# One transformer block on one core: the order of every engine's work drawn anew, waits split per half, gate and up as one 1408-column product

## The chip, the core and the metric

The kernel runs on one core of a Trainium2 chip. The core has five engines that each work through their own list of instructions in order and wait for each other by semaphores: TensorE (PE; its weight loads are shown apart as PEld), VectorE (DVE), ScalarE (ACT), GpSimd (POOL) and SyncE (SP), which here only issues DMAs. The metric is the device time of one launch in microseconds (us).

## What is computed

The block has adaptive layer norms, a linear attention with 16 heads, and a feed-forward network whose inputs and weights are rounded to blocks of 16 on an FP4 grid. Input x is 8 batches of 512 tokens by 256 channels; the feed-forward width is 704.

```
h   = layernorm(x) * (1 + ca) + sa                  # ca, sa, ga ... from silu(c) @ wmod, per batch
q, k, v = split(h @ w_qkv.T + b_qkv)                # 16 heads of 16
q   = softmax over a head's 16 channels / 4;  k = softmax over the 512 tokens
x   = x + ga * ((q @ (k.T @ v)) @ w_proj.T + b_proj)
h   = quant(layernorm(x) * (1 + cb) + sb)           # FP4 grid, blocks of 16
y   = silu(h @ quant(w_gate).T) * (h @ quant(w_up).T)
out = x + gb * (quant(y) @ quant(w_down).T)
```

## The kernel before

A batch is four tiles of 128 tokens (`T = 4`). All weights stay on the core; the prologue quantizes and transposes them. Products that must keep float32 accuracy are split: each operand has a high part and a low part in float32r, and `split_product` adds high x high, high x low and low x high for each of the two 128-channel halves.

The batches are software-pipelined by hand. Each engine has a function `step(b)` that is the body of a loop over 6 steps, with `m = b + 1` and `a = b + 2`: one step finishes the feed-forward part of batch b, does the attention's end and most of the feed-forward part of batch m, and begins the attention of batch a. What an engine does in which order is simply the order of the calls in its `step`; the prologue and the epilogue are written out the same way. The calls that the text below speaks of:

- Attention: `stats1`, `rstd1`, `norm_1` (layer norm), `turn_input` (PE transposes), `attention_input` and `attention_high` (ACT: scaled copy and its high part), `attention_low` (DVE L816: the low part), `keys` (PE), `k_max` (DVE) and `k_exp` (ACT), `queries_values` (PE) and `qv_bias` (DVE), `q_max`, `q_sub` (POOL L385), `q_exp`, `q_sum`, `q_norm` (POOL L393), `keys_values`, `kv_mask`, `fold_projection`, `m_scale`, `turn_queries`, `q_turned`, `attend` (PE) and `add_residual` (DVE). `residual` (POOL L380) makes the sum to which the attention is added, and its end lets the next batch's x be loaded into the same tile `x_in`.
- Feed-forward input: `stats2`, `rstd2`, `norm_2`, `modulate` (POOL L404, L407), `x_scales` (DVE L879 to L887, with the small L882), `x_magnitude` (ACT), `x_round` (DVE L893, L895), `x_dequant` (POOL L412), `turn_x` (PE), `x_high` (ACT), `x_low` (DVE), each for a half of a batch (two tiles).
- Per tile: `gate_bank_one`, `gate_up_bank_two`, `up_bank_three` (PE, three PSUM banks of 512 columns in `ps_gu`; the middle bank holds the last 192 gate columns and the first 320 up columns), `gate_tanh` (ACT L626), `h_gate` (DVE L906), `h_up` (L913), `h_scales` (L920 to L926), `h_scaled` (POOL L417), `h_magnitude` (ACT L630), `h_round` (DVE L931, L934), `h_dequant` (POOL L422), `turn_hidden` (PE transposes), `h_turned` (ACT), `down` (PE L1305), `down_gate` (DVE L940), `finish` (POOL L430) and a store by SP.

There is one set of gate and up banks, so a tile's `gate_bank_one` waits for the `h_gate` of the tile before it, and its `gate_up_bank_two` for that tile's `h_up`. The transposes share two banks, `ps_t`.

Of the kernel before, what the change touches and what calls it, by code (L numbers as in the profile page):

```python
# [33 lines left out]
P = 128  # L34
# [9 lines left out]
def adaln_block(nc, x, w_qkv, b_qkv, w_proj, b_proj, w_gate, w_up, w_down, c, wmod, out):  # L44
# [18 lines left out]
    with ctx:  # L63
# [18 lines left out]
        wgu_h = sb("wgu_h", [P, 2, KC, F], F32R)  # L82
        wgu_l = sb("wgu_l", [P, 2, KC, F], F32R)
# [179 lines left out]
        def _(sp):  # L263
            def load_x(b):
                sp.dma_start(x_in[:, :, :], x_tiles[b] if isinstance(b, int)
                             else x_tiles[bass.ds(b, 1)].rearrange("b p t d -> (b p) t d")).then_inc(x_loaded, 16)

            def load_rep(b):
                row = rows_dram[b:b + 1, :] if isinstance(b, int) else rows_dram[bass.ds(b, 1), :]
# [3 lines left out]
            def load_gb(b):  # L273
                row = rows_dram[b:b + 1, :] if isinstance(b, int) else rows_dram[bass.ds(b, 1), :]
                sp.dma_start(rep_gb[:, :], row[:, 4 * D:5 * D].to_broadcast([P, D])).then_inc(gb_loaded, 16)

            def next_rows(b):
                sp.wait_ge(n2_mod, 2 * (b + 2))
                load_rep(b + 2)

            def next_x(b):
                sp.wait_ge(xres_done, b + 3)
                load_x(b + 3)

# [1242 lines left out]
```

## Time and profile before

| | |
|---|---|
| runs of the kernel, median (lowest to highest of 3) | 488.47 us (486.8 to 489.76) |
| the profiled execution, its own time | 487.55 us |
| its span, first to last instruction | 485.9 us |
| DVE busy, PE busy in the span | 420.0 us, 420.0 us |
| POOL busy, ACT busy | 301.7 us, 207.1 us |
| mean granted TensorE clock (1 is 2.4 GHz) | 0.963 |

The span is the prologue (some 99 us), six steps of 53.9 us, and the epilogue (some 64 us). "Busy" is the share of time in which an engine has an instruction running; the matmuls overlap each other, so PE's busy time is its occupied time and not its peak. What lies between the span and the device time is 1.65 us.

### The profile page before, as it was taken

How to read it: one execution, taken by the hardware profiler on the slowest of the kernel's cores; microseconds unless marked ns; L12 is line 12 of the kernel's file. 1: busy time of each engine (PE TensorE's matmuls, PEld its weight loads, DVE VectorE, ACT ScalarE, POOL GpSimd, SP SyncE). 2: the span in 40 equal slices, each digit the busy share in tenths (PEclk: the TensorE clock that was granted, in tenths of full speed). 3: DMA queues.
4: the chain of work that ended last, by engine and by line, in shares of the span. 5: the costliest groups of instructions: out<-in, count | busy, mean ns of one | idle time of the engine just before them, and what ended most of it. 6: DMA issues, size and time to landing. Idle time of an engine off the chain costs nothing.

```text
span 485.9 us, 7006 instructions
## 1 busy us (share of the span) xinstructions
PE 420.0 (86%) x2252; PEld 357.6 (74%) x2252; DVE 420.0 (86%) x714; ACT 207.1 (43%) x369; POOL 301.7 (62%) x303
## 2 busy tenths in 40 slices
PE   1877569998989899898989898998989898979966
PEld 1555349976888788796888778886879688868854
DVE  4798888989999879988998999988998899988880
ACT  2624542546333733355334533463425533433430
POOL 4446659478386746586486657586467838595461
PEclk9999779999999989998999999998999899998997
DMA  8612011000110010100110011001010010000100
GB/s 237 224 39 63 1 45 44 0 2 22 45 55 22 11 54 12 64 0 33 32 54 22 11 54 54 22 0 65 0 54 22 21 43 11 22 1 23 34 11 32
DMA packets 17180, 18.90 MB, mean 39 GB/s; under 512 B 3456, under 2 KB 15368, under 8 KB 17168
## 3 DMA queue, kind: packets, MB, share of 16 engines
q1 hardware_dynamic: 17168, 18.74, 12.0%
q8 instruction: 7, 0.11, 0.1%
q14 instruction: 5, 0.04, 0.0%
HBM read 14.50 MB, written 4.24 MB: 39 GB/s over the span
## 4 chain that ended last, share of the span: by engine, by line
DVE 40%; POOL 19%; issue 18%; PE 14%; ACT 4%; DMA 2%; SPq 1%; POOLq 1%; DVEq 0%; ACTq 0%
DVE ffn L931 5%; DVE hT_l L816 5%; DVE qv L829 3%; PE ps_d L1305 3%; DVE ffn L906 3%; POOL x_quant L404 3%; POOL ln L367 3%; DVE hamax L920 3%; POOL x_quant L407 2%; POOL qs L393 2%; PE ps_o L1175 2%; DVE ffn L913 2%; DVE ffn L934 2%; POOL ffn L417 2%; DVE xscale L882 2%
## 5 line engine op out<-in xcount | busy, mean ns | idle before, releaser
L1175 PE MATMUL ps_gu<-wgu_h,xT_h 128*128 128x512 f32 (+3 forms) x256 | 92.2, 360 | 11.1 <-DVE ffn L913 8.4
L1305 PE MATMUL ps_d<-wd_T,hqT 128*128 128x256 f32 x384 | 92.0, 391 | 2.0 <-DVE down_g L940 1.4
L1177 PE MATMUL ps_gu<-wgu_h,xT_l 128*128 128x512 f32 (+3 forms) x256 | 85.0, 332 | 0.0
L1176 PE MATMUL ps_gu<-wgu_l,xT_h 128*128 128x512 f32 (+3 forms) x256 | 84.9, 332 | 0.0
L1305 PEld LDWEIGHTS ps_d<-wd_T,hqT 128*128 128x128 f32 x384 | 72.9, 196 | 12.4 <-DVE down_g L940 1.8
L422 POOL TENSOR_TENSOR hq<-ffn,hscale 128x704 f32<-128x704 f32 x32 | 45.9, 1435 | 33.0 <-DVE ffn L934 33.0
L417 POOL TENSOR_TENSOR ffn<-ffn,hinv 128x704 f32<-128x704 f32 x32 | 47.2, 1474 | 30.1 <-DVE hinv L926 30.0
L1175 PEld LDWEIGHTS ps_gu<-wgu_h,xT_h 128*128 128x128 f32 x256 | 49.0, 191 | 18.4 <-DVE ffn L913 9.5
L1176 PEld LDWEIGHTS ps_gu<-wgu_l,xT_h 128*128 128x128 f32 x256 | 49.1, 192 | 3.0
L1177 PEld LDWEIGHTS ps_gu<-wgu_h,xT_l 128*128 128x128 f32 x256 | 49.0, 191 | 2.9
L626 ACT ACTIVATE ffn<-ps_gu 128x704 f32<-128x704 f32 x32 | 24.0, 749 | 58.4 <-PE ps_gu L1177 58.4
L412 POOL TENSOR_TENSOR x_quant<-x_quant,xscale 128x512 f32<-128x512 f32 x16 | 18.3, 1144 | 37.1 <-DVE x_quant L895 37.1
L931 DVE SCALAR_TENSOR_TENSOR ffn<-ffn 128x704 f32<-128x704 f32 x32 | 40.6, 1269 | 0.8 <-ACT ffn L630 0.8
L934 DVE SCALAR_TENSOR_TENSOR ffn<-ffn 128x704 f32<-128x704 f32 x32 | 40.1, 1252 | 1.1
L906 DVE SCALAR_TENSOR_TENSOR ffn<-ffn,ps_gu 128x704 f32<-128x704 f32 x32 | 28.2, 882 | 14.1 <-ACT ffn L626 14.1
L430 POOL TENSOR_TENSOR late<-down_g,late 128x256 f32<-128x256 f32 x32 | 27.2, 851 | 19.6 <-DVE down_g L940 19.6
L1249 PE MATMUL ps_o<-m_sb,qT 128*128 128x256 f32 x128 | 30.9, 384 | 3.9 <-DVE m_sb L856 2.6
L1175 PE MATMUL ps_o<-hT_h,wk_h 128*128 128x512 f32 x32 | 16.7, 521 | 17.0 <-DVE hT_l L816 15.7
L1175 PE MATMUL ps_o<-wqv_h,hT_h 128*128 128x512 f32 x64 | 26.8, 419 | 4.3 <-ACT expk L599 2.2
L1249 PEld LDWEIGHTS ps_o<-m_sb,qT 128*128 128x128 f32 x128 | 23.4, 190 | 8.7 <-issue 4.3
L1169 PE MATMUL ps_t<-ident,hq 128*128 128x128 f32 x192 | 26.6, 275 | 3.7 <-POOL hq L422 3.6
L630 ACT ACTIVATE ffn<-ffn 128x704 f32<-128x704 f32 x32 | 25.2, 789 | 9.0 <-POOL ffn L417 9.0
(153 smaller groups left out, 984.7 us busy)
## 6 DMA issues: line engine op xcount, KB each, us to landing
x_in<-in_L_attn_x SPq DMA_DIRECT2D x8, 512.0 KB, 3.6
rep<-mod_rows SPq DMA_DIRECT2D x8, 512.0 KB, 3.7
out<-late SPq DMA_DIRECT2D x32, 128.0 KB, 1.7
late<-in_L_wmod SPq DMA_DIRECT2D x1, 1024.0 KB, 8.9
rep_gb<-mod_rows SPq DMA_DIRECT2D x8, 128.0 KB, 2.9
w_rows<-in_L_attn_w_qkv SPq DMA_DIRECT2D x1, 768.0 KB, 5.8
wd_rows<-in_L_ffn_w_down SPq DMA_DIRECT2D x1, 704.0 KB, 8.5
ffn<-in_L_ffn_w_gate SPq DMA_DIRECT2D x1, 640.0 KB, 5.3
```

The lines of the kernel that those rows point to most:

```text
L417: pool.tensor_tensor(blocks(ffn[:, t % 2, Y, :]), blocks(ffn[:, t % 2, H, :]), per_block(hinv[:, t % 2, :]), ALU.mult).then_inc(h_y, 1)
L422: pool.tensor_tensor(blocks(hq[:, t % 2, 0:F]), blocks(ffn[:, t % 2, Y, :]), per_block(hscale[:, t % 2, :]), ALU.mult).then_inc(h_hq, 1)
L430: pool.tensor_tensor(out_sb[:, t, :], down_g[:, t, :], x2_ffn[:, t, :], ALU.add).then_inc(out_done, 1)
L906: dve.scalar_tensor_tensor(tile[:, H, :], tile[:, TANH, :], 1.0, gate_ps, ALU.add, ALU.mult).then_inc(h_gated, 1)
L931: dve.scalar_tensor_tensor(tile[:, Y, :], tile[:, MAG, :], 1.5 * MAGIC, tile[:, Y, :], ALU.max, ALU.subtract).then_inc(h_t, 1)
L934: dve.scalar_tensor_tensor(tile[:, Y, :], tile[:, MAG, :], 1.5 * MAGIC, tile[:, Y, :], ALU.max, ALU.subtract).then_inc(h_q, 1)
L1169: return pe.transpose(dst, src, ident[0:src.shape[0], 0:src.shape[0]])
L1175: pe.matmul(dst, lh, rh, start=(i == 0), stop=False)
L1176: pe.matmul(dst, lh, rl, start=False, stop=False)
L1177: last = pe.matmul(dst, ll, rh, start=False, stop=(i == n - 1))
L1249: last = pe.matmul(ps_o[:, p, (t % 2) * D:(t % 2 + 1) * D], qT[:, k, t * P:(t + 1) * P], m_sb[:, k, :], start=(k == 0), stop=(k == KC - 1))
L1305: last = pe.matmul(ps_d[:, 0:D], hqT[:, t % 2, c_, :], wd_T[:, c_, :], start=(c_ == 0), stop=(c_ == FC - 1))
```

## The change

The work of the loop, the prologue and the epilogue is the same, but for four things in how it is cut:

- gate and up weights stand side by side in one tensor, so the middle bank is one product of 512 columns (6 matmuls) where it was 192 and 320 columns (12 matmuls);
- `split_product` does high x high of both halves first, and waits for the low parts only after that; `keys` waits for each half by itself, `gate_bank_one` for `x_high` first and for `x_low` later, `attend` and `keys_values` per half;
- `turn_hidden` is cut into a part for bank 0 and `turn_hidden_rest` for bank 1, and ScalarE's copies with it, and who may overwrite a transposing bank is now asked at the call by small functions that only wait (`input_read`, `hidden_read` and others);
- loads wait for what they overwrite inside `load_x`, `load_rep` and `load_gb`, and SP's list is new: it began with x, gate weights, c, modulation, qkv and up weights, and now begins with gate weights, x, c, up, modulation and qkv weights.

The order of the calls is new on all five engines, in the loop and around it. The loop's seam is moved too: `fold_projection(m)`, `kv_mask(m)`, `m_scale(m)`, `attend(m, 0)`, the first `h_turned` and `h_scales(b, 2)` have gone from the end of one step to the start of the next.

The code of these, cut to its core. The cut of the weights, of the split products and of the middle bank on TensorE:

```diff
-        wgu_h = sb("wgu_h", [P, 2, KC, F], F32R)
-        wgu_l = sb("wgu_l", [P, 2, KC, F], F32R)
+        wgu_h = sb("wgu_h", [P, KC, 2 * F], F32R)
+        wgu_l = sb("wgu_l", [P, KC, 2 * F], F32R)
...
-            def split_product(dst, pairs):
+            def split_product(dst, pairs, high_ready=None, low_ready=None):
 
                 n = len(pairs)
                 for i, (lh, ll, rh, rl) in enumerate(pairs):
+                    if high_ready is not None:
+                        high_ready(i)
                     pe.matmul(dst, lh, rh, start=(i == 0), stop=False)
+                for i, (lh, ll, rh, rl) in enumerate(pairs):
+                    if low_ready is not None:
+                        low_ready(i)
                     pe.matmul(dst, lh, rl, start=False, stop=False)
                     last = pe.matmul(dst, ll, rh, start=False, stop=(i == n - 1))
...
+            def gu_bank(t, n, low_ready=None):
                 p, tok = t // 2, slice((t % 2) * P, (t % 2 + 1) * P)
...
+                cols = slice(512 * n, min(512 * (n + 1), 2 * F))
+                return split_product(gate_up_ps[:, cols], [
+                    (xT_h[:, p, k, tok], xT_l[:, p, k, tok], wgu_h[:, k, cols], wgu_l[:, k, cols])
+                    for k in range(KC)], low_ready=low_ready)
...
-                gu_piece(b, t, 0, 512, F)
-                gu_piece(b, t, 1, 0, 1024 - F).then_inc(g_ps, 1)
+                else:
+                    pe.wait_ge(wt_lo, 10)
+                gu_bank(t, 1).then_inc(g_ps, 1)
```

The last calls of TensorE's epilogue:

```diff
-            turn_hidden(B - 1, 2)
+            down(B - 1, 2)
+            hidden_read(B - 1, 2, 0)
             turn_hidden(B - 1, 3)
-            down(B - 1, 2)
+            hidden_read(B - 1, 2, 1)
+            turn_hidden_rest(B - 1, 3)
             down(B - 1, 3)
```

GpSimd's prologue, from the gate weights on:

```diff
+            w_dequant(0)
             w_scaled(1)
-            w_dequant(0)
+            residual(0)
             q_sub(0, 0)
+            q_sub(0, 1)
             w_dequant(1)
-            q_sub(0, 1)
-            residual(0)
```

Three places of the loop, as the built programs list them. First TensorE where `keys` of batch a begins; `hTh_done` and `hTl_done` tell that the high and the low parts are there, and `x2_done` that a bank is free. Before:

```order
L1175 MATMUL ps_o<-hT_h,wk_h 128x512 [waits hTl_done]
L1176 MATMUL ps_o<-hT_l,wk_h 128x512
L1177 MATMUL ps_o<-hT_h,wk_l 128x512
L1175 MATMUL ps_o<-hT_h,wk_h 128x512
L1176 MATMUL ps_o<-hT_l,wk_h 128x512
L1177 MATMUL ps_o<-hT_h,wk_l 128x512
```

and now:

```order
L1276 MATMUL ps_o<-hT_h,wk_h 128x512 [waits hTh_done,x2_done]
L1276 MATMUL ps_o<-hT_h,wk_h 128x512 [waits hTh_done]
L1280 MATMUL ps_o<-hT_l,wk_h 128x512 [waits hTl_done]
L1281 MATMUL ps_o<-hT_h,wk_l 128x512
L1280 MATMUL ps_o<-hT_l,wk_h 128x512 [waits hTl_done]
L1281 MATMUL ps_o<-hT_h,wk_l 128x512
```

The two products of the high parts now stand ahead of the wait for the first low part, and the second low part is waited for two matmuls later.

Second VectorE from `h_gate(m, 1)` on, the part of a step in which tile 1 of batch m passes while tile 0 is rounded. Before (`h_gate`, `qv_bias`, `h_round` of tile 0, `h_up`, `q_max`, `h_scales`):

```order
L906 SCALAR_TENSOR_TENSOR ffn<-ffn,ps_gu 128x704 [waits h_tanh]
L829 TENSOR_TENSOR qv<-ps_o,bias_qv 128x512 [waits qv_ps]
L931 SCALAR_TENSOR_TENSOR ffn<-ffn 128x704 [waits h_abs]
L934 SCALAR_TENSOR_TENSOR ffn<-ffn 128x704 [waits h_t]
L913 TENSOR_TENSOR ffn<-ffn,ps_gu 128x704 [waits u_ps,h_gated]
L833 TENSOR_REDUCE qmax<-qv 128x32 [waits qv_done]
L920 TENSOR_REDUCE hamax<-ffn 128x11x4 [waits h_hq,h_done]
```

and now (`h_gate`, `x_low`, `h_up`, `h_round` of tile 0, `down_gate`, `h_scales`):

```order
L992 SCALAR_TENSOR_TENSOR ffn<-ffn,ps_gu 128x704 [waits h_tanh]
L985 TENSOR_TENSOR xT_l<-ps_t,xT_h 128x512 [waits xTh_done]
L999 TENSOR_TENSOR ffn<-ffn,ps_gu 128x704 [waits u_ps,h_gated]
L1017 SCALAR_TENSOR_TENSOR ffn<-ffn 128x704 [waits h_abs]
L1020 SCALAR_TENSOR_TENSOR ffn<-ffn 128x704 [waits h_t]
L1028 TENSOR_TENSOR down_g<-ps_d,rep_gb 128x256 [waits d_ps,gb_loaded]
L1006 TENSOR_REDUCE hamax<-ffn 128x11x4 [waits h_hq,h_done]
```

`h_up`, which frees the middle bank for TensorE, has moved ahead of the rounding of tile 0.

Third GpSimd around `x_dequant(m, 0)`. Before (`finish(b, 0)`, `h_scaled(b, 3)`, `x_dequant(m, 0)`, `finish(b, 1)`, `modulate(m, 1)`):

```order
L430 TENSOR_TENSOR late<-down_g,late 128x256 [waits d_gated,out_stored0]
L416 REGISTER_ALU
L417 TENSOR_TENSOR ffn<-ffn,hinv 128x704 [waits h_inv]
L412 TENSOR_TENSOR x_quant<-x_quant,xscale 128x512 [waits x_q]
L430 TENSOR_TENSOR late<-down_g,late 128x256 [waits d_gated,out_stored1]
L404 TENSOR_TENSOR x_quant<-x_quant,rep 128x512 [waits n2_done,rep_loaded]
L407 TENSOR_TENSOR x_quant<-x_quant,rep 128x512 [waits n2_scaled]
```

and now (`finish(b, 0)`, `x_dequant(m, 0)`, `modulate(m, 1)`, `h_scaled(b, 3)`):

```order
L465 TENSOR_TENSOR late<-down_g,late 128x256 [waits d_gated]
L447 TENSOR_TENSOR x_quant<-x_quant,xscale 128x512 [waits x_q]
L439 TENSOR_TENSOR x_quant<-x_quant,rep 128x512 [waits n2_done,rep_loaded]
L442 TENSOR_TENSOR x_quant<-x_quant,rep 128x512 [waits n2_scaled]
L451 REGISTER_ALU
L452 TENSOR_TENSOR ffn<-ffn,hinv 128x704 [waits h_inv]
```

`h_scaled(b, 3)` has moved behind `x_dequant(m, 0)` and `modulate(m, 1)`, so GpSimd has nothing to run while it waits there for the rounded x.

## Rows read from the trace of the kernel before

**Rows 1.** The page's chain that ended last, shares of the span by engine.

```profile
DVE 40%; POOL 19%; issue 18%; PE 14%; ACT 4%; DMA 2%; SPq 1%; POOLq 1%; DVEq 0%; ACTq 0%
```

**Rows 2.** Stretches: length, busy us of PE, PEld, DVE, ACT, POOL; clock, DMA share, GB/s.

```profile
206.80:260.70 53.90, 49.90 (x275) 43.15 (x273) 48.39 (x85) 24.01 (x43) 34.99 (x36) 0.97 0.10 32
260.70:314.60 53.90, 49.48 (x281) 42.87 (x280) 49.78 (x89) 24.62 (x45) 35.84 (x37) 1.00 0.10 32
...
225.00:227.60 2.60, 2.60 (x8) 1.91 (x7) 1.30 (x3) 0.78 (x2) 2.60 (x3) 0.50 0.01 3
...
0.00:99.10 99.10, 71.42 (x359) 57.36 (x360) 82.83 (x143) 43.29 (x77) 54.81 (x59) 0.93 0.26 80
422.30:485.90 63.60, 51.16 (x266) 44.03 (x264) 44.17 (x64) 19.61 (x35) 35.77 (x34) 0.93 0.06 19
```

**Rows 3.** TensorE in time order in one step: start, us, [idle before].

```profile
223.47 0.50 PE L1175 MATMUL ps_o<-hT_h,wk_h 128*128 128x512 f32 x1 [2.09 <-DVE hT_l L816]
...
224.99 0.63 PE L1175 MATMUL ps_o<-hT_h,wk_h 128*128 128x512 f32 x1
...
227.55 0.98 PE L1169 MATMUL ps_t<-ident,x_quant 128*128 128x128 f32 x4
...
232.91 0.25 PE L1175 MATMUL ps_gu<-wgu_h,xT_h 128*128 128x192 f32 x1
...
234.46 0.82 PE L1169 MATMUL ps_t<-ident,hq 128*128 128x128 f32 x6
...
241.60 0.39 PE L1175 MATMUL ps_o<-wqv_h,hT_h 128*128 128x512 f32 x1
...
242.98 0.35 PE L1175 MATMUL ps_gu<-wgu_h,xT_h 128*128 128x384 f32 x1
...
249.24 0.36 PE L1175 MATMUL ps_gu<-wgu_h,xT_h 128*128 128x192 f32 x1 [1.40 <-DVE ffn L913]
```

**Rows 4.** VectorE in time order in the same step.

```profile
220.40 3.01 DVE L816 TENSOR_TENSOR hT_l<-hT,hT_h 128x512 fp32r<-128x512 f32 x2
...
229.88 0.89 DVE L931 SCALAR_TENSOR_TENSOR ffn<-ffn 128x704 f32<-128x704 f32 x1
...
232.32 0.88 DVE L882 TENSOR_SCALAR xscale<-xamax 128x32 f32<-128x32 f32 x1
...
244.33 2.39 DVE L931 SCALAR_TENSOR_TENSOR ffn<-ffn 128x704 f32<-128x704 f32 x1
246.75 1.63 DVE L934 SCALAR_TENSOR_TENSOR ffn<-ffn 128x704 f32<-128x704 f32 x1
```

**Rows 5.** GpSimd in time order in the same step.

```profile
221.03 1.83 POOL L417 TENSOR_TENSOR ffn<-ffn,hinv 128x704 f32<-128x704 f32 x1
...
231.77 1.39 POOL L422 TENSOR_TENSOR hq<-ffn,hscale 128x704 f32<-128x704 f32 x1 [2.60 <-DVE ffn L934]
...
243.56 2.41 POOL L380 TENSOR_TENSOR x_res<-x_in,rep 128x1024 f32<-128x1024 f32 x1
245.92 1.72 POOL L393 TENSOR_TENSOR qs<-qs,qinv 128x512 f32<-128x512 f32 x1
```

**Rows 6.** VectorE in the prologue, in time order.

```profile
47.81 1.41 DVE L807 BATCH_NORM_STATS2 bn<-x_in 128x6 f32<-128x256 f32 x4 [1.42 <-DMA x_in<-in_L_attn_x]
...
56.33 0.69 DVE L816 TENSOR_TENSOR hT_l<-hT,hT_h 128x512 fp32r<-128x512 f32 x1 [0.26 <-ACT hT_h L595]
...
59.33 0.18 DVE L882 TENSOR_SCALAR xscale<-xamax 128x32 f32<-128x32 f32 x1
```

**Rows 7.** The chain at the end: start, us, what.

```profile
472.02 1.40 POOL hq L422
...
474.45 4.17 PE ps_d L1305 x12
...
479.20 2.87 PE ps_d L1305 x12
```

More of the change, by code:

```diff
@@ L334, in _, with step @@
+            load_wproj()
+            load_biases()
+            store_rows()
             load_rep(0)
+            load_wdown()
+            load_x(1)
+            load_rep(1)
+            load_x(2)
             load_gb(0)
-            next_x(-2)
-            next_rows(-1)
-            next_x(-1)
+            load_rep(2)
+            store(0, 0)
+            def step(b):
+                m = b + 1
+                load_gb(m)
+                store(b, 1)
+                load_x(b + 3)
+                load_rep(b + 3)
+                store(b, 2)
+                store(b, 3)
+                store(m, 0)
@@ L354, in _ @@
+            store(B - 3, 3)
+            store(B - 2, 0)
+            store(B - 2, 1)
+            store(B - 2, 2)
+            load_gb(B - 1)
+            store(B - 2, 3)
+            store(B - 1, 0)
+            store(B - 1, 1)
+            store(B - 1, 2)
+            store(B - 1, 3)
             for t in range(T):
@@ L1026, in _ @@
+            attention_low(0, 1)
+            k_max(0, 0)
+            modulation_rows()
+            k_max(0, 1)
+            qv_bias(0, 0)
+            w_round(1)
+            qv_bias(0, 1)
+            qv_bias(0, 2)
+            q_max(0, 0)
+            weight_low(4)
+            qv_bias(0, 3)
+            q_max(0, 1)
+            weight_low(5)
+            weight_low(6)
+            q_sum(0, 0)
             kv_mask(0)
-            for p in range(2):
-                q_sum(0, p)
+            stats1(1)
@@ new lines, in _ @@
+            keys(0, 0)
+            turn_weight(3)
+            turn_weight(4)
+            keys(0, 1)
+            queries_values(0, 0)
+            turn_weight(5)
+            queries_values(0, 1)
+            pe.wait_ge(mod_sb, 1)
+            turn_keys(0, 0)
+            turn_weight(6)
+            queries_values(0, 2)
+            queries_values(0, 3)
+            pe.wait_ge(mod_sb, 2)
+            turn_keys(0, 1)
+            turn_weight(7)
+            keys_values(0)
+            fold_projection(0)
@@ L1421, in _ @@
+            turn_keys(1, 1)
             turn_down(2)
+            up_bank_three(0, 2)
+            keys_values(1)
+            keys_read(1, 0)
+            turn_hidden(0, 0)
+            gate_bank_one(0, 3)
+            hidden_read(0, 0, 0)
             turn_queries(1, 0)
-            up_bank_three(0, 2)
-            attend(1, 0)
-            gate_bank_one(0, 3)
-            pe.wait_ge(wd_done, 3)
             def step(b):
                 m, a = b + 1, b + 2
+                keys_read(m, 1)
+                turn_hidden_rest(b, 0)
+                down(b, 0)
+                fold_projection(m)
+                queries_read(m, 0)
+                turn_hidden(b, 1)
+                hidden_read(b, 0, 1)
```

879 lines of the change are left out of this document (498 added, 381 removed).

## The prediction

> **What bounds the kernel now.** I read the chain that ended last first: VectorE has 40% of it, GpSimd 19%, TensorE 14% [rows 1]. So the end is set by VectorE and by what hands work to and fro around it, though TensorE is busy as long (420.0 us each). The stretches come next [rows 2], of which two of the six steps stand there: a step of the loop takes 53.9 us, in which VectorE is busy 48.4 and TensorE 49.9. Neither is full. The second row is a step in which TensorE had its full clock of 2.4 GHz throughout (1.00); it takes the same 53.9, with VectorE busy 49.8. So the clock does not set the step; the two engines do, by waiting for each other. Where, the rows in time order show [rows 3]: TensorE stands 2.09 us ahead of `keys`, until the low parts of h are there (L816), and 1.40 us ahead of a middle bank, until `h_up` has read it. After the first of these the clock is at 1.2 GHz from 225.0 to 227.6 (0.50 in rows 2).
>
> Why are the low parts late? Two L816 take 3.01 us [rows 4] where one alone takes 0.69 [rows 6]. In the same time GpSimd runs `h_scaled`, itself stretched to 1.83 [rows 5]. The other long VectorE rows have the same neighbour: L931 from 244.33 lasts 2.39 where its like takes 0.89, and it ends 0.75 after GpSimd's `residual` (243.56 + 2.41); the L934 behind it ends 0.74 after GpSimd's `q_norm`; L882 takes 0.88, not 0.18, and ends 0.04 after `h_dequant` [rows 4 to 6]. These instructions stood until the GpSimd instruction beside them was over. A page of the Trainium skill says the same: "SBUF — State Buffer", section "Who interferes with whom", has the port pair that VectorE shares with GpSimd as an exclusive lock for a whole instruction, for VectorE instructions with two SBUF inputs against GpSimd ones that read SBUF; the rows agree.
>
> In one step that costs VectorE: L816 3.01 - 1.38 = 1.6; the four L931 1.6 (nearly all of it the one at 2.39); the four L934 1.5 (two of about 1.63); L882 0.7. Sum 5.4. So VectorE's work by itself is 48.4 - 5.4 = 43.0 a step, its stops for GpSimd are 5.4, its idle time 5.5.
>
> TensorE's work by itself: the second six `keys` matmuls at half clock took 227.55 - 224.99 = 2.6 instead of 1.4, and the four transposes after them some 0.3 too much: 1.5 in all, so 49.9 - 1.5 = 48.4 [rows 3].
>
> **The change part by part.**
>
> *The middle bank as one product.* The 192 and 320 columns take 234.46 - 232.91 = 1.55 us; six matmuls of 512 columns take 242.98 - 241.60 = 1.38 [rows 3]. That is 0.17 a tile, 0.7 a step: 48.4 becomes 47.7. The skill's "TensorE: Matmul & The Clock Gate", section "Back-to-back issue gap", gives a warm matmul its columns over 2.4 GHz and only 2.5 ns on top. By it the twelve matmuls would cost just 6 x 2.5 = 15 ns more than the six, 0.06 us a step, and the saving below would be 0.6 x 6 = 4 us smaller (an estimate from that page); the rows here show more than ten times that, and I go by them.
>
> *Waits per half in `keys`.* Two high products of some 0.23 us each run before the first low part is needed, worth at most 0.5 by itself. More comes from the next edit.
>
> *GpSimd's list.* `h_scaled(b, 3)` now stands behind `x_dequant(m, 0)`, for which GpSimd waits idle while VectorE makes both L816, so these should run alone: 1.6 back. `residual(a)` is now beside `h_scales` and `q_sum`, reductions, and no longer beside `h_round(m, 0)`: 1.5 back, and 0.7 with the L934. I went through the new lists of all engines, with the durations of the step above, and find VectorE still standing for GpSimd at L882 of the second half (0.3, `h_scaled(b, 3)`), at `x_round(m, 1)` (0.2, `finish`) and at `h_round(m, 1)` (0.6, `q_norm(a, 0)`): 1.1 left of 5.4.
>
> *VectorE's list.* `h_up(m, 1)` goes ahead of `h_round(m, 0)`: the middle bank is free before TensorE comes to it, so the 1.40 goes. What is late next, by the same walk: `h_round(b, 2)` waits 0.5 (its `h_scaled` stands behind `q_norm(m, 1)`), `add_residual(m, 0)` 0.4 (behind ScalarE's copy of x2), `x_scales(m, 0)` 0.5 (its `modulate` stands behind the second `rstd2`), `x_low` and `qv_bias` 0.5, and the small stops between statistics and their aggregation some 1.0. Sum 2.9 of idle time, where 5.5 is now.
>
> *The moved seam.* `down(b, 0)` now stands ahead of `fold_projection(m)`, so `m_scale` and `attend(m, 0)` come later after `keys_values` than they did; and `turn_hidden_rest(b, 1)` must wait until `q_turned(m, 1)` has been copied, which stands behind `h_magnitude(b, 2)` on ScalarE. I find TensorE idle 0.4 there, 0.5 at `m_scale` and 0.7 around `turn_x` and the first `queries_values`: 1.6.
>
> *Sum for a step.* VectorE 43.0 + 1.1 + 2.9 = 47.0. TensorE 47.7 + 1.6 = 49.3, the larger. A step of 49.3 saves 4.6, six steps 27.6. The bounds: were TensorE never to wait, 47.7 (saves 37); were only half of the stops and idles gone, some 52.5 (saves 8).
>
> *SP and the loads* cost nothing: in the loop x and the rows of the next batch have many us to land, as they do now. `load_x(a + 1)` follows `residual(a)`, which is earlier.
>
> *Prologue.* VectorE is busy 82.8 of 99.1 [rows 2]. Before the change the second batch's x cannot be loaded until `residual(0)`, which stands behind both `q_sub` and `w_dequant(1)` on GpSimd, and its statistics begin at 47.81 after a stop for that load [rows 6]. `residual(0)` goes ahead of these, and `w_scales(2)`, the rounding of the weights and the statistics are put where VectorE waited. Against it: gate and up weights are loaded ahead of what modulation needs, so the first attention starts some 3 us later, and `q_sub(0, 0)` stands behind `residual(0)`. I take 5 saved; bounds 3 lost (only the late start counts) and 10 saved (out of 16.3 idle).
>
> *Epilogue.* At the end the last `h_dequant` (472.02) is followed by transposes, two `down` of 4.17 and 2.87, and the store [rows 7]. Now the first of the two stands ahead of the last transposes and runs under the last rounding. That gives 2.9 to 4.2 back, less what the three VectorE items moved in from the loop cost. I take 3; bounds 0 and 6.
>
> *Total.* 27.6 + 5 + 3 = 35.6 from the profiled execution's own 487.55: 452.0. The median of the runs is 0.9 above that execution.
>
> **The rivals.**
>
> *The waits come back at other places.* GpSimd now waits at `x_dequant(m, 0)` with `modulate(m, 1)`, `h_scaled(b, 3)` and `h_dequant(b, 3)` queued behind it. Any delay of `x_round(m, 0)` is then passed on to `x_scales(m, 1)` and `h_round(b, 3)`, and so to VectorE. For it: GpSimd is busy 35.0 of 53.9 [rows 2], so it has slack that it doesn't use now. Against it: in the walk it is in time. Price: half the gain of the loop is lost, a step of 52.3, saving 9.6, with the 8 around the loop: 470.
>
> *TensorE packs better*: a step at 48.0, 10 from the prologue, 4 from the tail: 487.55 - 35.4 - 14 = 438.
>
> *Slower, by VectorE standing for GpSimd.* Who meets whom is a matter of a microsecond. If each of the four roundings of a step met GpSimd as the one at 244.33 does (1.50 + 0.74), both L816 and both L882 as now, the stops would be 9.0 + 1.6 + 1.4 = 12.0. With idle 2.9 the step is 43.0 + 12.0 + 2.9 = 57.9, 4.0 x 6 = 24 longer, less 8 around the loop: 503.5. It turns slower than now from stops of about 8.0 a step. Against it: three of the four meet an idle GpSimd in the walk. The same page of the skill, "SBUF — State Buffer", has it that the order of issue decides who stands; by that rule too it hangs on the order alone.
>
> **How the numbers follow.** The forecast (444 to 460) has 0.58, better (below 444) 0.10, the waits back (460 to 476) 0.21, no change 0.04, slower 0.07. The predicted time is 452. The range 440 to 475 takes in the second case and most of the third and leaves out under 2 in 10. Faster by more than 0.5% (which is about what a measurement of this kernel can tell): 0.58 + 0.10 + 0.20 = 0.88; the same 0.05; slower 0.07.
>
> **What would show it.** A step near 49.3; TensorE busy over 95% of it with a clock of 1.00 and no stop over 1 us ahead of `keys` or a middle bank; both L816 near 0.7 each; L931 and L934 near 0.95 on average, where 0.89 and their share of the stops above make 1.3; 6 matmuls of 512 columns a middle bank at some 0.23 each; batch 1's statistics ahead of 47.8; one `down` after the last rounding. The prediction is wrong if a step stays above 52, which the waits of GpSimd at `x_dequant` or of TensorE at `m_scale` would show, or if the L931 and L934 stay at 1.3.

## The result and the profile after

The changed kernel takes 436.69 us (median of 4 runs, 434.04 to 438.8), the kernel before 487.81 in the same session: ratio 0.895, 95% interval 0.8913 to 0.8987. That is faster, and more so than the range 440 to 475 allowed. The profiled execution took 434.04 (span 432.0), so 18.0 less than the 452.0 forecast. Two of the four took 434.04 and 435.13 at a mean granted clock of 0.992, the other two 438.26 and 438.8 at 0.984.

The chain that ended last, shares of the span by engine, in the profile after:

```profile
PE 65%; issue 10%; DVE 9%; POOL 8%; DMA 3%; ACT 2%; SPq 1%; POOLq 0%; DVEq 0%
```

VectorE has gone from 40% to 9%, TensorE from 14% to 65% [rows 1]. The stretches show why: two steps of the loop, the prologue, the epilogue (length, busy us of PE, PEld, DVE, ACT, POOL, clock, DMA share, GB/s):

```profile
181.70:228.80 47.10, 46.87 (x250) 40.33 (x249) 43.22 (x85) 23.78 (x44) 32.21 (x35) 1.00 0.12 36
228.80:275.90 47.10, 46.87 (x249) 40.36 (x248) 43.21 (x85) 23.79 (x44) 32.21 (x35) 1.00 0.12 36
0.00:87.40 87.40, 64.75 (x309) 49.26 (x310) 72.34 (x133) 40.79 (x73) 51.28 (x57) 0.96 0.29 91
370.20:432.00 61.80, 53.12 (x265) 43.66 (x263) 43.31 (x77) 22.44 (x39) 35.98 (x37) 1.00 0.07 22
```

A step takes 47.1 us instead of 53.9 [rows 2], TensorE is busy 46.87 of it, at full clock. VectorE is busy 43.2, its own 43.0 and hardly a stop. Six steps save 40.8 of the 53.9 by which the span got shorter; some 13 lie in the prologue (99.1 to 87.4) and the epilogue (63.6 to 61.8). Since the seam of the loop has moved, work has gone from one of these stretches to another, so their two differences do not say what each part saved.

TensorE in time order, at `keys`, at `turn_x`, over a middle bank, and at the transposes ahead of another (start, us, [idle before]):

```profile
197.97 2.76 PE L1427 MATMUL ps_d<-wd_T,hqT 128*128 128x256 f32 x12
200.37 0.81 PE L1276 MATMUL ps_o<-hT_h,wk_h 128*128 128x512 f32 x2
201.02 0.40 PE L1280 MATMUL ps_o<-hT_l,wk_h 128*128 128x512 f32 x1
...
203.75 0.63 PE L1268 MATMUL ps_t<-ident,x_quant 128*128 128x128 f32 x4 [0.23 <-POOL x_quant L447]
...
207.19 0.64 PE L1276 MATMUL ps_gu<-wgu_h,xT_h 128*128 128x512 f32 x2
...
208.59 0.63 PE L1276 MATMUL ps_o<-wqv_h,hT_h 128*128 128x512 f32 x2
...
222.77 0.60 PE L1268 MATMUL ps_t<-ident,expk 128*128 128x128 f32 x4
223.13 0.71 PE L1276 MATMUL ps_gu<-wgu_h,xT_h 128*128 128x512 f32 x2
```

Where 2.09 and 1.40 us of idle time stood [rows 3], there is none; the one stop of the step is 0.23, at `turn_x`. A middle bank takes 208.59 - 207.19 = 1.40. VectorE and GpSimd in the same step:

```profile
199.85 1.29 DVE L896 TENSOR_TENSOR hT_l<-hT,hT_h 128x512 fp32r<-128x512 f32 x2
...
207.31 0.29 DVE L968 TENSOR_SCALAR xscale<-xamax 128x32 f32<-128x32 f32 x1
...
220.95 0.88 DVE L1017 SCALAR_TENSOR_TENSOR ffn<-ffn 128x704 f32<-128x704 f32 x1
221.87 0.89 DVE L1020 SCALAR_TENSOR_TENSOR ffn<-ffn 128x704 f32<-128x704 f32 x1
```

```profile
202.54 1.06 POOL L447 TENSOR_TENSOR x_quant<-x_quant,xscale 128x512 f32<-128x512 f32 x1 [4.14 <-DVE x_quant L981]
...
206.17 1.40 POOL L452 TENSOR_TENSOR ffn<-ffn,hinv 128x704 f32<-128x704 f32 x1
...
216.01 2.42 POOL L415 TENSOR_TENSOR x_res<-x_in,rep 128x1024 f32<-128x1024 f32 x1
```

Two L896 (L816 before) take 1.29, not 3.01; the rounding of tile 0 takes 0.88 and 0.89, not 2.39 and 1.63 [rows 4]; `h_scaled` takes 1.40, not 1.83 [rows 5]. GpSimd waits 4.14 idle at `x_dequant`, in the time of the low parts. In the prologue batch 1's statistics begin at 42.17 (47.81 before, [rows 6]):

```profile
42.17 1.41 DVE L886 BATCH_NORM_STATS2 bn<-x_in 128x6 f32<-128x256 f32 x4 [0.56 <-DMA x_in<-in_L_attn_x]
```

The chain at the end:

```profile
421.45 2.83 PE ps_d L1427 x12
425.60 2.84 PE ps_d L1427 x12
```

The first of these products runs while the last tile is rounded; before, it came behind it, at 4.17 [rows 7].

### The profile page after: what moved, and what is told of

It reads as the page before. It is cut to its first block, busy times and chain, and to the rows that moved or that the text cites. A ratio compares the mean times of both kernels' runs of the same rounds, so it can differ in the third digit from the quotient of the medians.

```text
span 432.0 us, 6717 instructions
## 1 busy us (share of the span) xinstructions
PE 399.2 (92%) x2060; PEld 335.1 (78%) x2060; DVE 376.5 (87%) x714; ACT 206.0 (48%) x369; POOL 279.2 (65%) x303
## 4 chain that ended last, share of the span: by engine, by line
PE 65%; issue 10%; DVE 9%; POOL 8%; DMA 3%; ACT 2%; SPq 1%; POOLq 0%; DVEq 0%
PE ps_d L1427 10%; PE ps_t L1268 9%; PE ps_gu L1276 8%; PE ps_gu L1280 8%; PE ps_gu L1281 8%; PE ps_o L1361 6%; PE ps_o L1276 3%; PE ps_o L1336 3%; PE ps_o L1281 3%; PE ps_o L1280 3%; POOL x_quant L439 2%; POOL x_quant L447 2%; PE ps_o L1343 1%; DMA late<-in_L_wmod 1%; DVE late L950 1%
## 5 line engine op out<-in xcount | busy, mean ns | idle before, releaser
L1280 PE MATMUL ps_gu<-wgu_l,xT_h 128*128 128x512 f32 (+1 forms) x192 | 73.5, 383 | 0.0
L1281 PE MATMUL ps_gu<-wgu_h,xT_l 128*128 128x512 f32 (+1 forms) x192 | 73.1, 381 | 0.0
L1276 PE MATMUL ps_gu<-wgu_h,xT_h 128*128 128x512 f32 (+1 forms) x192 | 64.0, 414 | 3.5 <-DVE ffn L992 2.1
L1280 PEld LDWEIGHTS ps_gu<-wgu_l,xT_h 128*128 128x128 f32 x192 | 36.7, 191 | 6.6 <-DVE xT_l L985 0.9
L1276 PEld LDWEIGHTS ps_gu<-wgu_h,xT_h 128*128 128x128 f32 x192 | 33.7, 194 | 9.1 <-ACT xT_h L672 2.5
L684 ACT ACTIVATE hqT<-ps_t 128x512 f32<-128x512 f32 x32 | 19.0, 594 | 35.2 <-PE ps_t L1268 35.2
L1020 DVE SCALAR_TENSOR_TENSOR ffn<-ffn 128x704 f32<-128x704 f32 x32 | 28.5, 892 | 1.1
L1017 DVE SCALAR_TENSOR_TENSOR ffn<-ffn 128x704 f32<-128x704 f32 x32 | 28.2, 881 | 0.9 <-ACT ffn L680 0.9
L1006 DVE TENSOR_REDUCE hamax<-ffn 128x44 f32<-128x704 f32 x32 | 28.1, 880 | 0.8
L999 DVE TENSOR_TENSOR ffn<-ffn,ps_gu 128x704 f32<-128x704 f32 x32 | 28.2, 881 | 0.5
L415 POOL TENSOR_TENSOR x_res<-x_in,rep 128x1024 f32<-128x1024 f32 x8 | 20.6, 2578 | 11.8 <-DMA rep<-mod_rows 11.8
```

The lines of the kernel that those rows point to most:

```text
L999: dve.tensor_tensor(tile[:, H, :], tile[:, H, :], up_ps, ALU.mult).then_inc(h_done, 1)
L1017: dve.scalar_tensor_tensor(tile[:, Y, :], tile[:, MAG, :], 1.5 * MAGIC, tile[:, Y, :], ALU.max, ALU.subtract).then_inc(h_t, 1)
L1020: dve.scalar_tensor_tensor(tile[:, Y, :], tile[:, MAG, :], 1.5 * MAGIC, tile[:, Y, :], ALU.max, ALU.subtract).then_inc(h_q, 1)
L1276: pe.matmul(dst, lh, rh, start=(i == 0), stop=False)
L1280: pe.matmul(dst, lh, rl, start=False, stop=False)
L1281: last = pe.matmul(dst, ll, rh, start=False, stop=(i == n - 1))
```

## The experiments

All times are medians; each run was timed beside the kernel before, and its ratio to that has its 95% interval. A step is the distance from one `fold_projection` of the loop to the next in the run's trace. The changed kernel has 0.895 and 47.13; the kernel before has 53.9 in most of its steps.

| run | us | ratio | step |
|---|---|---|---|
| e1 changed, bank two split | 440.84 | 0.9036 (0.9011 to 0.9061) | 47.74 |
| e4 changed, GpSimd back | 449.0 | 0.9217 (0.9185 to 0.9249) | 49.23 |
| e5 changed, h_up back | 438.13 | 0.8977 (0.8947 to 0.9006) | 47.32 |
| e6 changed, keys wait for all | 439.42 | 0.9001 (0.8972 to 0.903) | 47.71 |
| e13 changed, these four back | 460.3 | 0.943 (0.9406 to 0.9455) | 50.96 |
| e16 changed, k_exp back | 439.62 | 0.9012 (0.8987 to 0.9037) | 47.82 |
| e17 changed, turn_x back | 440.35 | 0.9011 (0.8979 to 0.9043) | 47.83 |
| e2 before + merge | 487.97 | 1.0011 (0.9991 to 1.0031) | 53.0 to 53.9 |
| e3 before + GpSimd | 481.81 | 0.9882 (0.9849 to 0.9915) | 52.55 |
| e7 e3 + VectorE | 487.65 | 0.9987 (0.9964 to 1.001) | 53.34 |
| e8 e7 + merge, waits per half | 483.83 | 0.9918 (0.9889 to 0.9948) | 52.85 |
| e12 e8 + turn_x | 473.14 | 0.9695 (0.9671 to 0.9719) | 50.98 |
| e14 e12 + k_exp | 471.71 | 0.9666 (0.9638 to 0.9693) | 50.83 |
| e18 e14 + turn_hidden | 467.77 | 0.9594 (0.9567 to 0.962) | 50.0 to 50.3 |
| e15 before + turn_x, k_exp | 493.24 | 1.0107 (1.0076 to 1.0138) | 53.1, then 54.56 |
| e9 changed, tail back | 440.28 | 0.9012 (0.8986 to 0.9037) | 47.13 |
| e10 changed, residual(0) back | 441.14 | 0.9044 (0.902 to 0.9069) | 47.13 |
| e11 changed, wmod first | 432.44 | 0.8867 (0.8835 to 0.8899) | 47.13 |

The steps of the kernel before are not all alike. The stretch at full clock in [rows 2] was cut to the same length as the one ahead of it, and it holds 281 matmuls where a step has 273. From one `fold_projection` to the next the step at full clock (first row below) takes 53.07 us; those with a mean clock of 0.97 take 53.9 (second row, the next step), and only the first step of the loop is longer, 54.5:

```profile
254.10:307.20 53.10, 48.68 (x273) 42.05 (x273) 49.14 (x85) 24.04 (x44) 35.04 (x36) 1.00 0.10 32
307.20:361.10 53.90, 49.90 (x274) 43.14 (x273) 48.40 (x85) 24.05 (x44) 35.01 (x36) 0.97 0.09 32
```

So the half clock behind the stop at `keys` costs 0.8 us in the steps that have it; e2 shows the same (53.0 at 1.00, 53.9 at 0.97). In their traces all other runs but e15 have 1.00 in the whole loop, so 0.8 of what they save against 53.9 is the clock that came back.

### The parts that the forecast named, in the kernel before

e2 takes only the merge, with the weights side by side as in the changed kernel.

```diff
-                gu_piece(b, t, 0, 512, F)
-                gu_piece(b, t, 1, 0, 1024 - F).then_inc(g_ps, 1)
+                gu_piece(b, t, 0, 512, 1024).then_inc(g_ps, 1)
```

> The kernel before with the merge of the middle bank alone. If TensorE's own work set the time before: 5.4 us shorter, 482.4 us. If the two engines' waits for each other (VectorE standing for GpSimd) set it: at most 1.5 us shorter, 486 to 488 us, with the stop ahead of the middle bank longer by what the products got shorter.

Nothing came of it. TensorE in time order in e2, ahead of the bank:

```profile
302.07 0.50 PE L1175 MATMUL ps_gu<-wgu_h,xT_h 128*128 128x512 f32 x1 [1.53 <-DVE ffn L913]
```

Nearly what the product got shorter (0.15, e1 below), the stop ahead of it got longer: 1.53, where 1.40 stood [rows 3].

e3 takes only GpSimd's order in the loop.

```diff
-                h_scaled(b, 3)
                 x_dequant(m, 0)
-                finish(b, 1)
                 modulate(m, 1)
+                h_scaled(b, 3)
                 h_dequant(b, 3)
+                finish(b, 1)
...
                 q_sub(a, 0)
+                residual(a)
                 h_scaled(m, 0)
                 finish(b, 2)
-                residual(a)
-                q_norm(a, 0)
                 h_dequant(m, 0)
                 q_sub(a, 1)
+                q_norm(a, 0)
```

> The kernel before with GpSimd's order in the loop changed alone (h_scaled of the last tile behind the first x_dequant, the residual beside reductions, q_norm behind h_dequant). If VectorE's stops for GpSimd are the cause: both L816 near 0.7 us, no L931 above 1.5, the step about 50.5 (3.4 less), 467 us. If TensorE's order and waits are the cause and VectorE's stops only fill idle time: step above 53, 483 us or more.

A step of e3, and in it ScalarE's and TensorE's rows:

```profile
251.00:303.55 52.55, 48.78 (x273) 41.91 (x272) 45.14 (x84) 24.02 (x44) 33.34 (x36) 1.00 0.10 32
```

```profile
279.89 0.79 ACT L630 ACTIVATE ffn<-ffn 128x704 f32<-128x704 f32 x1 [2.29 <-POOL ffn L417]
280.58 0.67 ACT L599 ACTIVATE expk<-ps_o,kbias 128x512 f32<-128x512 f32 x1
...
281.49 0.47 PE L1175 MATMUL ps_o<-wqv_h,hT_h 128*128 128x512 f32 x1 [1.39 <-ACT expk L599]
```

VectorE's busy time falls from 48.4 to 45.1, as the theory says, but the step falls by 1.4 alone, 0.5 of it beyond the clock: neither theory's number. Now that `h_scaled(b, 3)` is later, ScalarE stands 2.29 us for it in `h_magnitude(b, 3)`, and the second `k_exp`, next in ScalarE's list, is late for TensorE. One stop has been exchanged for another, two engines further on.

e7 adds VectorE's order, e8 the merge and the waits per half (`split_product` and `keys` as in the changed kernel). The diff is e7's on VectorE:

```diff
                 x_low(m, 0)
-                h_round(b, 3)
-                x_scales(m, 1)
                 qv_bias(a, 0)
-                x_round(m, 1)
+                x_scales(m, 1)
+                h_round(b, 3)
                 qv_bias(a, 1)
                 h_gate(m, 0)
+                q_max(a, 0)
+                x_round(m, 1)
                 h_up(m, 0)
-                q_max(a, 0)
...
+                h_up(m, 1)
                 h_round(m, 0)
-                h_up(m, 1)
```

> The kernel before with GpSimd's order in the loop (as in the run of that alone) and with VectorE's order fitted to it: h_round of the last tile behind x_scales of the second half, x_round of the second half behind h_gate, h_up of tile 1 ahead of h_round of tile 0. If GpSimd's and VectorE's orders pay only together: VectorE's wait of 2.4 us for h_magnitude is gone, step 49.5 to 51, 460 to 470 us. If TensorE's order (what stands where around attend, keys and the down products) is the larger part: step still above 52, 479 us or more.

A step of e7 is 53.34, 0.8 longer than e3's, as its second theory had it. The stop for `k_exp` is still there (1.36), and TensorE now stands at `turn_x` too, for the half of x that VectorE rounds later than in e3:

```profile
292.35 0.65 PE L1169 MATMUL ps_t<-ident,x_quant 128*128 128x128 f32 x4 [1.58 <-POOL x_quant L412]
```

> The run before this one with the merge of the middle bank and the waits per half of keys added: all that the change names, but TensorE's, ScalarE's and SP's orders, the prologue and the epilogue as they stood. If these named parts are the gain of the loop: step 48 to 49, 452 to 460 us. If the order of TensorE and ScalarE is the larger part: step above 51, 470 us or more.

All that the forecast credited with a gain in the loop is in e8, and a step is 52.85. A step of e8, then TensorE's stops of over 0.5 us in it:

```profile
251.90:304.74 52.84, 48.39 (x249) 39.72 (x248) 43.71 (x84) 24.07 (x44) 33.22 (x36) 1.00 0.10 32
```

```profile
282.37 0.70 PE L1177 MATMUL ps_o<-wqv_h,hT_h 128*128 128x512 f32 x2 [1.73 <-ACT expk L599]
...
290.29 0.65 PE L1169 MATMUL ps_t<-ident,x_quant 128*128 128x128 f32 x4 [1.75 <-POOL x_quant L412]
```

VectorE stands for GpSimd 0.7 at most (43.71 against 43.0), the stops at `keys` and at the middle bank are gone, no engine is full, and still the step is 1.1 shorter only (0.2 beyond the clock). Two other stops hold TensorE, and through it all engines.

### TensorE's and ScalarE's order, step by step

e12 moves `turn_x` on TensorE (and `x_high` and `x_low` to match), e14 swaps two steps on ScalarE, e18 moves `turn_hidden`. e15 makes the first two moves in the kernel before, without the named parts.

```diff
-                turn_x(m, 1)
                 gate_bank_one(m, 1)
                 turn_keys(a, 0)
                 gate_up_bank_two(m, 1)
+                turn_x(m, 1)
...
-                h_magnitude(b, 3)
                 k_exp(a, 1)
+                h_magnitude(b, 3)
...
-                turn_hidden(b, 3)
                 queries_values(a, 2)
                 up_bank_three(m, 0)
+                turn_hidden(b, 3)
```

> The run with the named parts in the kernel before, with one step of TensorE's order added: turn_x of the second half behind bank two of tile 1 instead of ahead of bank one (and its copies moved to match on ScalarE and VectorE). If single waits add up: the stop of 1.75 us at turn_x is gone and the step falls by about that, 51.1, 473 us. If the step is set by a ring of waits through all engines and this stop lies beside it: the step stays above 52.3, 480 us or more.

> The run with turn_x moved, with one swap on ScalarE added: k_exp of the second bank ahead of h_magnitude of the last tile, which waits for GpSimd. If the moves on each engine pay stop by stop: TensorE's stop of 1.75 us for expk is gone and the step falls from 50.98 to some 49.3, 463 us. If another wait closes in behind it: step above 50.4, 469 us or more.

> The run with turn_x and k_exp moved, with one more step of TensorE's order added: turn_hidden of the last tile behind bank three of tile 0, where it does not wait for GpSimd's h_dequant. If the stop of 1.77 us that is left was the next one to set the step: step 49.0 to 49.5, 460 to 464 us. If again another wait closes in: step above 50.2, 468 us or more.

> The kernel before with the two moves alone (turn_x of the second half later on TensorE, k_exp ahead of h_magnitude on ScalarE), without the four named parts. If these two stops set the step by themselves: 50.5 to 52, 468 to 477 us. If they are stops that the new GpSimd order first made: no difference, 486 to 489 us.

The first move pays in full, as its first theory said: 1.87 a step for a stop of 1.75. The next two pay 0.15 and some 0.6 for stops of 1.75 and 1.77, at or near what their second theories said. Each time the next wait had been close behind, as TensorE's largest stop in e12, in e14 and in e18 shows:

```profile
276.37 0.70 PE L1177 MATMUL ps_o<-wqv_h,hT_h 128*128 128x512 f32 x2 [1.75 <-ACT expk L599]
```

```profile
278.35 0.87 PE L1169 MATMUL ps_t<-ident,hq 128*128 128x128 f32 x6 [1.77 <-POOL hq L422]
```

```profile
287.79 2.02 PE L1234 MATMUL ps_o<-expk_tok,qv 128*128 128x128 f32 x16 [1.15 <-ACT expk_tok L604]
```

The size of a stop is thus no price: it says how late the slowest input is, not how late the second slowest. Without the named parts the same two moves cost 0.7 a step (e15), against both expectations; its trace has two L816 in 3.01 and a rounding at 2.33, as before. Its one step at full clock takes 53.12, like the 53.07 before; the steps with a mean clock of 0.97 take 54.56, where the like ones before take 53.9. So it loses in the steps with half clock only; why these cost 1.4 here and 0.8 before stays open.

### The same parts taken out of the changed kernel

e1 makes bank two of two products again, e4 puts two of GpSimd's steps back, e5 `h_up(m, 1)` behind `h_round(m, 0)`, e6 has `keys` wait for both low parts first; e13 does all four.

```diff
-                gu_bank(t, 1).then_inc(g_ps, 1)
+                gu_bank(t, 1, cols=slice(512, F))
+                gu_bank(t, 1, cols=slice(F, 1024)).then_inc(g_ps, 1)
...
+                h_scaled(b, 3)
                 x_dequant(m, 0)
                 modulate(m, 1)
-                h_scaled(b, 3)
...
-                residual(a)
                 h_scaled(m, 0)
                 q_sub(a, 1)
+                finish(b, 2)
+                residual(a)
                 h_dequant(m, 0)
-                finish(b, 2)
...
-                h_up(m, 1)
                 h_round(m, 0)
+                h_up(m, 1)
...
+                pe.wait_ge(hTl_done, 2 * a + 2)
...
-                                              for k in range(KC)], high_ready, low_ready).then_inc(k_ps, 1)
+                                              for k in range(KC)]).then_inc(k_ps, 1)
```

> The changed kernel with its middle bank made by two products again (192 and 320 columns), nothing else. If TensorE now sets the step and the rows price the merge (0.17 us a tile, 32 tiles): 5.4 us longer, 442 us. If the merge saves only 15 ns a tile, as the skill's back-to-back figure has it: 0.5 us, 437 us. If VectorE still sets the step and TensorE has slack: no difference, 436.7 us.

> The changed kernel with these GpSimd steps put back where they stood in the loop (h_scaled of the last tile ahead of x_dequant, the residual beside the rounding). If the stops are the cause: both low parts back at 3 us, a rounding at 2.4, TensorE stops some 1.5 ahead of keys, step 49 to 50.5, 449 to 457 us. If the new order of the other engines has made room for the stops (VectorE idle 3.9 a step now): step below 47.5, under 440 us.

> The changed kernel with h_up of tile 1 put back behind h_round of tile 0 on VectorE. If the early release of the middle bank is part of the gain: TensorE stops some 1 us ahead of bank two of tile 2 again, step 47.9 to 48.4, 441 to 445 us. If the other moves have left slack there: step 47.1 to 47.3, 436 to 438 us.

> The changed kernel with keys waiting for both low parts before its first product, as before. If the waits per half are part of the gain: TensorE stops 0.5 to 1.3 us ahead of keys, step 47.6 to 48.4, 440 to 445 us. If the low parts are now early enough: step 47.1 to 47.3, 436 to 438 us.

> The changed kernel with all four named parts taken back together: GpSimd's order, h_up behind h_round, keys waiting for both low parts, the middle bank as two products; the orders of TensorE and ScalarE, the rest of VectorE's, prologue and epilogue stay. If these stay the larger part of the gain: the four cost about the sum of their single runs (12.3 + 1.4 + 2.7 + 4.1 = 20.5), 450 to 460 us. If the four cover for each other, and it needs any one of them: 470 us or more.

e1: 0.61 a step, 0.15 a tile. With TensorE as the bound the merge is worth nearly what the rows said (0.17). The Trainium skill's "TensorE: Matmul & The Clock Gate", section "Back-to-back issue gap", has a formula for the gap of a single warm matmul, from which 15 ns a tile follow (an estimate); the 0.15 us measured is ten times that, and the measurement decides. e4: VectorE stands again, in other places than expected (VectorE, then GpSimd, in one step):

```profile
254.74 1.32 DVE L968 TENSOR_SCALAR xscale<-xamax 128x32 f32<-128x32 f32 x1
...
278.09 2.82 DVE L1017 SCALAR_TENSOR_TENSOR ffn<-ffn 128x704 f32<-128x704 f32 x1
```

```profile
254.63 1.39 POOL L452 TENSOR_TENSOR ffn<-ffn,hinv 128x704 f32<-128x704 f32 x1
...
277.77 2.38 POOL L415 TENSOR_TENSOR x_res<-x_in,rep 128x1024 f32<-128x1024 f32 x1
```

L968 lasts until `h_scaled` is over and L1017 past the end of the residual (277.77 + 2.38 = 280.15; 278.09 + 2.82 = 280.91); the low parts stay at 1.28, since `h_scaled` is now done before them. VectorE is busy 46.0 a step, 2.8 more, and the step is 2.1 longer: in the new order these stops do count. e5 and e6 cost 0.2 and 0.6 a step by their traces (the intervals of their ratios overlap that of the changed kernel); for `h_up` there is nearly enough slack without the move, for the waits per half there is not. The four at once cost 3.8, somewhat more than their sum of 3.5, and the stops ahead of `keys` and bank two are back (TensorE in e13):

```profile
259.71 2.76 PE L1423 MATMUL ps_d<-wd_T,hqT 128*128 128x256 f32 x12
263.84 0.70 PE L1276 MATMUL ps_o<-hT_h,wk_h 128*128 128x512 f32 x2 [1.37 <-DVE hT_l L896]
...
286.22 0.60 PE L1268 MATMUL ps_t<-ident,expk 128*128 128x128 f32 x4
288.37 0.47 PE L1276 MATMUL ps_gu<-wgu_h,xT_h 128*128 128x192 f32 x2 [1.55 <-DVE ffn L999]
```

So of the 6.8 a step the named parts carry 3.8 when taken out of the whole change, and 1.1 when put in first (e8), 0.8 of that the clock. The other 3 to 5.7 belong to what moved beside them. The three moves of TensorE's and ScalarE's order account for 2.6 of the 5.7 (e12, e14, e18); the last 3.1, from e18's 50.2 to 47.1, no run took apart.

e16 and e17 take single moves of that order out of the changed kernel.

```diff
+                h_magnitude(b, 3)
                 k_exp(a, 1)
-                h_magnitude(b, 3)
...
                 queries_values(a, 3)
-                gate_bank_one(m, 1)
                 input_read(a, 1)
                 turn_hidden_rest(b, 3)
-                gate_up_bank_two(m, 1)
                 hidden_read(b, 3, 1)
                 turn_x(m, 1)
+                gate_bank_one(m, 1)
+                gate_up_bank_two(m, 1)
                 up_bank_three(m, 1)
```

(In e17 `gate_bank_one` goes behind `turn_hidden_rest(b, 3)` and its waits as well, since that and `turn_x` write one bank of `ps_t`.)

> The changed kernel with h_magnitude of the last tile put back ahead of the second k_exp on ScalarE, that one swap. If ScalarE's list is part of the gain: k_exp comes 3.5 us later, TensorE stops about 1 us ahead of the second queries_values, step 47.7 to 48.5, 440 to 445 us. If it has slack: under 438 us.

> The changed kernel with turn_x of the second half put back ahead of bank one of tile 1 on TensorE. If the place of turn_x is part of the gain: TensorE stops 1.5 to 3 us there, step 48.6 to 50, 446 to 455 us. If it has slack: under 438 us.

Each costs 0.7 a step: e16 is at the lower end of what its first theory expected, e17 below it and above the second. The stops that come back are smaller than in the old order: 0.45 for `k_exp` in e16, where e8 has 1.73, and 0.53 at `turn_x` in e17, for ScalarE's copy out of the bank and no longer for `x_dequant`, where e8 has 1.75.

### Prologue and epilogue

e9 puts the last transposes ahead of the last but one `down`, e10 puts `residual(0)` behind both `q_sub` and `w_dequant(1)`, and e11 loads the modulation weights ahead of the up weights.

```diff
-            down(B - 1, 2)
             hidden_read(B - 1, 2, 0)
             turn_hidden(B - 1, 3)
             hidden_read(B - 1, 2, 1)
             turn_hidden_rest(B - 1, 3)
+            down(B - 1, 2)
...
-            residual(0)
             q_sub(0, 0)
             q_sub(0, 1)
             w_dequant(1)
+            residual(0)
...
             load_c()
-            load_up()
             load_wmod()
+            load_up()
```

> The changed kernel with the transposes of the last tile ahead of the last but one down product again, as before. If that product was hidden under the last rounding: one more product of 2.8 us behind the last transposes, 439 to 440 us. If the end is set elsewhere (the store, GpSimd's last additions): under 437.5 us.

> The changed kernel with residual(0) put back behind both q_sub and w_dequant(1) on GpSimd in the prologue. If the early load of the second batch's x carries the gain of the prologue: its statistics begin 4 to 5 us later and the time is 439 to 442 us. If TensorE's work in between hides it: under 438 us.

> The changed kernel with the modulation weights loaded ahead of the up weights. If the late start of TensorE (12.91 us, where it was 9.87 before the change) is a cost in the prologue: TensorE starts some 2 to 3 us earlier and the time is 434 to 435.5 us. If VectorE's work on the up weights, which then land later, sets the prologue: 436.5 us or more.

e9 costs 3.6 us (3.0 by the ratios, whose intervals touch), e10 4.5, both close to what their first theories said. TensorE at the end of e9, and VectorE in e10's prologue:

```profile
426.73 1.51 PE L1268 MATMUL ps_t<-ident,hq 128*128 128x128 f32 x6 [3.28 <-POOL hq L457]
428.03 5.08 PE L1427 MATMUL ps_d<-wd_T,hqT 128*128 128x256 f32 x12
```

```profile
49.46 1.41 DVE L886 BATCH_NORM_STATS2 bn<-x_in 128x6 f32<-128x256 f32 x4 [7.65 <-DMA x_in<-in_L_attn_x]
```

In e9 TensorE stands 3.28, and the product after it takes 5.08 instead of 2.83, so that this execution, its slowest, takes 66.1 us from the last `fold_projection` to the end, where the changed kernel takes 60.5. In e10 batch 1's statistics wait 7.65 us for its x. e11 is 4.2 us faster than the changed kernel (intervals apart), more than its first theory said, and the fastest kernel here: TensorE starts at 11.14 instead of 12.91. Part of e10's and e11's differences is the clock. All five runs of e10 have a mean clock of 0.984, and against the changed kernel's two runs at 0.984 they are 2.6 longer; e11's two runs at 0.992 are 1.1 shorter than the changed kernel's two at 0.992, as its profiled span is 0.9 shorter.

## Why the prediction was wrong

The direction held, and so did the mechanism by which the engines were to stop waiting for each other. The step that failed is the *sum for a step*, in its second half: "TensorE 47.7 + 1.6 = 49.3, the larger". It measured 46.9 + 0.2 = 47.1, and six times 2.2 is 13 of the 18 us missed. The step lies even below the 47.7 that the forecast gave for a TensorE that never waits, so the work itself was put too high, and not only the waits. The rival *TensorE packs better* (a step at 48.0, 14 around the loop, 438) came nearest; it had a chance of 0.10 and names no cause.

**TensorE's own work, 0.8 too large.** The forecast took TensorE's busy time, less the half clock, as its work: 48.4, and 47.7 with the merge. The half clock was taken off nearly right, for the step at full clock above is busy 48.68. But busy time is not work. e1 runs the same matmuls as the kernel before, the split bank among them, and has one stop of 0.26; it is busy 47.47 in a step:

```profile
191.74:239.47 47.73, 47.47 (x273) 42.11 (x272) 43.26 (x84) 23.68 (x43) 32.13 (x36) 1.00 0.11 36
```

That is 1.2 less than 48.68, since a stop shows as busy in part. In e13 the twelve `down` products ahead of the stop at `keys` count 2.76, where in the changed kernel the next product follows after 200.37 - 197.97 = 2.40; the transposes ahead of bank two count 0.60, where the next follows after 0.36. So these two stops add 0.36 and 0.24 to the busy time; behind a product of 512 columns (0.40 counted, 0.23 to the next) a stop adds 0.16. By such spacings the four stops of over 0.4 us in the step at full clock add 1.0 of the 1.2. e13 without its split banks (0.61, e1) would be busy 47.3, 0.4 over the changed kernel, and its two stops cover that. e8 is busy 48.4, 1.5 over the changed kernel for the same work; its five stops add 0.8 of that, and the rest was not taken apart.

**Waits of TensorE, 1.6 forecast, 0.23 measured.** The stops placed at `m_scale`, ahead of the rest of tile 1's transposes and at the first `queries_values` did not come; that at `turn_x` did. Why the walk had them late was not taken apart.

**VectorE, 47.0 forecast.** Its own work of 43.0 was right (43.2 busy with 0.2 of stops, where 1.1 was put: `x_round` 0.13, L968 0.11, and nothing at `h_round(m, 1)`). Its idle time came out at 3.9, where 2.9 was put, 1.5 of it at `m_scale` behind the `down` that was moved ahead of `fold_projection`. It cost nothing, because TensorE was full.

**What the gain was put down to.** The forecast credited GpSimd's list with the largest part, and `h_up` and the waits per half with the rest. Each is real (e4, e5, e6), but by themselves in the old order they give 1.1 of 6.8 (e8), 0.8 of that the clock. The step before was a ring of waits through four engines: take one stop out, and the next input is late by nearly as much (e3, e14, e18). The work of VectorE and that of TensorE bound a step from below; that the larger is also its length holds only when the ring is open in all places. With the full change it was, which the forecast took for granted; by its sums alone (TensorE 47.7, VectorE 43.7, and no stop that it knew of left) e8 would have come out at 48 to 49, as its first theory has it, not at 52.85.

**The merge.** 0.7 a step forecast; 0.61 in the changed kernel (e1), nothing in the one before (e2). About right; that only a full TensorE collects it stands in e2's expectation, not in the forecast.

**Two readings that were wrong, without harm to the number.** The forecast says that a step at full clock takes the same 53.9, so that the clock does not set the step; it takes 53.07, and the clock sets 0.8. And it prices the rival *the waits come back* at a step of 52.3, called half of the gain lost; half of 4.6 would be 51.6 and 466 us, and 52.3 is a loss of two thirds.

**Around the loop: 8 forecast, some 13 measured.** The tail: 3 forecast, 3.0 to 3.6 by e9; right. The prologue was mis-sized: the early `residual(0)` alone is worth 4.5 (e10; 2.6 at equal clock), and the late start, 3 in the forecast, is there and can be had back (4.2, e11; 1.1 at equal clock). That leaves some 8 to 9 (13 - 3.6 - 4.5 + 4.2, or 13 - 3.6 - 2.6 + 1.1) for the other moves of prologue and epilogue, which no run took apart.

**What was to show it.** Clock 1.00, no stop over 1 us, low parts at 0.65, L1017 and L1020 at 0.88 and 0.89, middle bank at 0.23 a product, statistics at 42.17, one `down` behind the last rounding: all came. The step near 49.3 did not.

## What to carry to other kernels

Where no engine is full, don't price a stop by its length: ask of each waiting instruction how late its second latest input is, for that is what the step keeps. Orders of engines that feed each other pay together; one moved alone mostly trades its stop for another (e3, e7, e14), though e12's move paid in full. Two stretches of equal length are not two steps of equal length: measure a step from one instruction to its next occurrence. Before a full engine's busy time is taken for its work, take off what each stop adds to it, by the spacing of the same instructions where nothing stops them; the ends of matmuls are modelled in these profiles.

## What the runs showed of the hardware

After a stop of 3.28 us TensorE ran its next products almost wholly at the lower of its two clocks, 1.2 GHz (e9, granted clock 0.54):

```profile
428.00:433.10 5.10, 5.10 (x14) 3.74 (x12) 0.00 (x0) 0.72 (x2) 0.00 (x0) 0.54 0.08 29
```

The first twelve of them took 5.08 us for 2.83, so 2.25 us on top of the stop. The lower clock does not follow every stop of a length: in the kernel before, the stop at `keys` of 2.09 us at 223.47 was followed by it, and the stop of 2.10 at 277.38 was not. A VectorE instruction with a single small SBUF input, L968 (128 x 32), stood 1.1 us for GpSimd's `h_scaled` (e4), while the reductions L1006 and L922 ran at 0.87 and 0.63 beside the residual in the changed kernel. The forecast's sentence on two SBUF inputs does not cover L968 (its L882). Another instruction of the same kind did not stand: L1009, whose input is read in pieces of 4 out of 5, took 0.20 beside the same residual, and never more than 0.21 in the 20 traces here, in most of its 640 executions beside a running GpSimd instruction. That the pieces are the reason no run shows.
